# Loading the second copy of the edges as 112 and 15 rows instead of 127 in a two-layer graph kernel

### What is the reference?

```python
edge_index = jnp.stack([src, dst])
# layer 0: gather, add a vector per edge type, sum per destination, GRU cell
msg = h[edge_src] + relvectors[edge_rel]
red = jax.ops.segment_sum(msg, edge_dst, num_segments=h.shape[0])
x = _layernorm(x + _gru_cell(red, h, w_ih, w_hh, b_ih, b_hh), axis=-1)
# layer 1: the other way round, sums per source, scaled by degree
deg_rsqrt = jax.lax.rsqrt(deg)
vals = deg_rsqrt[src] * deg_rsqrt[dst]
msgs = vals[:, None] * (x @ W.T)[dst]
x = _layernorm(x + jax.ops.segment_sum(msgs, src, num_segments=N), axis=-1)
```

### What does the change do?

The 127 whole rows of each of the three arrays are loaded by two transfers, of rows 0 to 111 and 112 to 126, and the last row by a third as before. That makes 9 transfers for 6, each counting the semaphore on by 16, so the two waits for it go from 96 to 144. Bytes, addresses and the order of the queue are otherwise the same.

```diff
 FULL = E // P
+SPLIT = REAL_P // 16 * 16
 REST = E - FULL * P
...
             for t, a in ((dst_i, dst), (src_i, src), (typ_i, etype)):
-                sp.dma_start(t[0:REAL_P, :], a[0:REAL_P * C].rearrange("(p c) -> p c", c=C)).then_inc(s_edges, 16)
+                for p, z in ((0, SPLIT), (SPLIT, REAL_P)):
+                    sp.dma_start(t[p:z, :], a[p * C:z * C].rearrange("(p c) -> p c", c=C)).then_inc(s_edges, 16)
                 sp.dma_start(t[REAL_P:REAL_P + 1, 0:REAL_C],
                              a[REAL_P * C:E].rearrange("(p c) -> p c", p=1)).then_inc(s_edges, 16)
...
-                dve.wait_ge(s_edges, 96)
+                dve.wait_ge(s_edges, 144)
                 prepare()
...
-            dve.wait_ge(s_edges, 96)
+            dve.wait_ge(s_edges, 144)
             dve.wait_ge(s_bias, 3)
             prepare_second()
```

### What did one profiled run look like?

How to read it: one execution, slowest core, us unless ns; L and a number is a source line. 1 busy time by engine, 2 the same in 40 slices (tenths; PEclk the granted TensorE clock), 3 DMA queues, 4 the chain that set the end, 5 groups by cost and what they waited for, 6 DMA issues and landing times.

```text
span 2285.3 us, 42580 instructions
## 1 busy us (share of the span) xinstructions
PE 1952.7 (85%) x9408; PEld 1477.3 (65%) x9408; DVE 1715.0 (75%) x3013; ACT 908.9 (40%) x3068; POOL 1611.7 (71%) x1763
## 2 busy tenths in 40 slices
PE   2689989799999989999946889798887998777996
PEld 1567767567777767777725667576665776565885
DVE  5299998999999967888856777577866876444676
ACT  0100000246666544444435776176724776000123
POOL 6577777777777767776307777777777777777772
PEclk7889999899999999999968999999999999999998
DMA  4344444444444456665515333333333333333334
GB/s 137 91 132 142 153 146 145 131 141 143 142 141 141 141 158 184 192 187 180 187 56 169 106 105 106 105 105 106 106 105 105 104 107 105 104 106 105 106 104 154
DMA packets 133583, 296.05 MB, mean 130 GB/s; under 512 B 30854, under 2 KB 67232, under 8 KB 133366
## 3 DMA queue, kind: packets, MB, share of 16 engines
q0 software_dynamic: 79872, 218.21, 33.2%
q10 hardware_dynamic: 36800, 58.47, 7.5%
q1 hardware_dynamic: 16694, 16.78, 2.3%
HBM read 261.34 MB, written 32.00 MB: 128 GB/s over the span
## 4 chain that ended last, share of the span: by engine, by line
PE 38%; POOL 18%; issue 14%; DMA 11%; DVE 9%; SPq 4%; DVEq 3%; ACT 1%; POOLq 0%; ACTq 0%
PE ps L1635 23%; POOL rows L556 18%; DMA rows<-gdram,ids 9%; PE ps L1831 4%; SPq L410 2%; PE ps L1833 2%; PE ps L1851 2%; PE ps L1789 2%; DVE sums L848 2%; PE ps L1699 1%; PE ps L1821 1%; SPq L426 1%; DVE sums L911 1%; PE ps L1781 1%; DVEq L753 1%
## 5 line engine op out<-in xcount | busy, mean ns | idle before, releaser
L1635 PE MATMUL ps<-rows,onehot 128*128 x5632 | 1355.6, 394 | 219.3 <-SPq L417 142.8
L1635 PEld LDWEIGHTS ps<-rows,onehot 128*128 128x128 f32 x5632 | 1060.7, 193 | 449.6 <-issue 277.6
L556 POOL DMA_INDIRECT rows<-in_x_dram,ids x832 | 797.5, 959 | 284.9 <-issue 238.7
L556 POOL DMA_INDIRECT rows<-gdram,ids x832 | 787.9, 947 | 252.3 <-issue 209.2
L831 DVE TENSOR_TENSOR sums<-sums,ps 128x256 f32 x400 | 167.1, 418 | 340.1 <-PE ps L1635 325.9
L802 DVE SCALAR_TENSOR_TENSOR onehot<-tkey,node_p,ps 128x512 f32<-128x512 f32 x403 | 297.9, 739 | 9.9 <-issue 7.7
L848 DVE TENSOR_TENSOR sums<-ps,sums 128x800 f16<-128x800 f32 (+1 forms) x156 | 215.4, 1414 | 1.2 <-issue 1.2
L746 DVE SCALAR_TENSOR_TENSOR onehot<-tkey,node_p,ps 128x1024 f32<-128x1024 f32 x154 | 195.7, 1271 | 1.8 <-DVE steps_i L725 1.0
L1408 ACT ACTIVATE rows<-rows,a 128x208 f16<-128x208 f16 x312 | 116.2, 454 | 192.4 <-DVE rows L740 192.4
L1362 ACT COPY sums<-ps 128x256 f32<-128x256 f32 x49 | 18.3, 373 | 339.1 <-PE ps L1691 325.7
L1408 ACT ACTIVATE wT<-rows,a 128x208 f16<-128x208 f16 x312 | 116.1, 454 | 92.5 <-DVE rows L740 92.5
(11 more groups left out here) (281 smaller groups left out, 1986.2 us busy)
## 6 DMA issues: line engine op xcount, KB each, us to landing
xpd<-sums ACTq DMA_DIRECT2D x48, 384.0 KB, 3.3
sums<-xpd ACTq DMA_DIRECT2D x48, 384.0 KB
rows<-in_x_dram,ids POOLq DMA_INDIRECT x832, 2.8
rows<-gdram,ids POOLq DMA_INDIRECT x832, 2.8
xt<-in_x_dram ACTq DMA_DIRECT2D x96, 128.0 KB, 2.3
gdram<-sums ACTq DMA_DIRECT2D x48, 128.0 KB
out_dram<-sums SPq DMA_DIRECT2D x5, 896.0 KB
sums<-gdram SPq DMA_DIRECT2D x4, 896.0 KB
```

What stands on the lines that cost most here:

```text
L556: pool.indirect_dma_start(rows[:, at:at + D], None, source, bass.IndirectOffsetOnAxis(ap=ids[:, p, s * h + k:s * h + k + 1], axis=0)).then ...
L1635: prod = M.matmul(ps[:, h, 0:width], onehot[:, u % U, k, :], rows[:, bass.ds(at + k * stride, width)], start=(k == 0), stop=(k == q - 1))
```

### How fast was the old version?

| | |
|---|---|
| runs (3) | median 2290.62 us, 2290.11 to 2294.85 |
| profiled execution, its own time | 2287.15 us |
| its span | 2285.3 us |
| mean granted TensorE clock | 0.958 |
| busy: PE, DVE, POOL, ACT | 85%, 75%, 71%, 40% |
| chain that ended last | PE 38%, POOL 18%, issue 14%, DMA 11%, DVE 9%, SPq 4% |

### Did it help?

The kernel now needs 0.83% less time.

| | before | after |
|---|---|---|
| median of the runs (4 and 4) | 2291.91 us (2290.11 to 2294.85) | 2273.06 us (2271.46 to 2275.31) |
| profiled execution, its own time | 2287.15 us | 2275.31 us |
| span | 2285.3 us | 2273.4 us |
| mean granted TensorE clock | 0.958 | 0.958 |

The ratio is 0.9917, with a 95% interval of 0.9900 to 0.9934: faster by 18.9 us between the medians, but by only 11.8 us between the two profiled executions.

A forecast was written before the change was run, and what follows sets the result against it. Layer 0 up to 383 us was taken as bound by GpSimd's rate of issue, so only its two stops count: 12.73 + 3.50 = 16.2 us, 2290.62 - 16.2 = 2274.4 us; range 2266 to 2282, 8 in 10 or a little more.

The forecast's parts named there:

- GpSimd's two stops: GpSimd's waits of 13.03 and 3.80 us for a free ring place both go: 12.73 + 3.50 = 16.2 us gained.
- the second stop: GpSimd's 3.80 us wait until 140.42 us, for step 9 to end; it goes, gaining 3.50 us.
- step 20: TensorE's walk in layer 0: its wait for a group to land grows from 0.75 to about 6 us.
- The loads: SP's queue at the start: the split loads spread, 1.27 MB takes 3.8 us, SP reaches the ring at 14 to 21 us.
- Step 0: First step of TensorE's walk: moves from 68.44 to about 41.4 us, bound by VectorE's one-hots, 27.0 us earlier.
- Steps 1 to 9: TensorE's early walk: step 5 waits until 76.1 us, step 7 comes 21.7 us earlier, step 9 ends at 117.9.
- Steps 42 and 48: Later steps of TensorE's walk: gathers still end their waits, so both move by 16.2 us, no more and no less.
- Everything behind: From step 48 on, counts, placing, GRU and layer 1 are shifted as they are: 2287.15 - 16.2 = 2270.9 us profiled.
- A: Rival: all of the consumer's gain counts, the end moves by 21.7 to 27.0 us, to 2263.6 to 2268.9; 6%.
- B: Rival: half the gain, from late gathers, a remaining second stop or a cold stretch; 8 to 13 us; 14%.
- C: Rival: the split loads don't spread in SP's queue, so no difference, 2290.6 to 2293.6 us; 6%.
- D: Rival: TensorE's clock stays at 1.2 GHz from step 20 to 42, the end 40 us later, 2330; 2%.

The follow-up runs named there:

- e2: The kernel before without the second copy of the edges, its six loads left out; 2272.51 us, ratio 0.9910.
- e3: The changed kernel with the loads split into 113 and 14 rows instead of 112 and 15; 2286.66 us, ratio 0.9977.
- e1: The changed kernel run again with no edit; 2273.83 us, ratio 0.9916 against the kernel before.
- e5: The kernel before run again with no edit, for a second profile; one run, 2293.08 us, span 2291.2 us.
- e4: The changed kernel with only dst_i split, src_i and typ_i loaded as 127 rows again; 2272.38 us, ratio 0.9919.
- e7: The changed kernel with VectorE's clearing of half of sums0 moved to GpSimd and the weights loaded later; 2277.62 us, ratio 0.9940.
- e9: The changed kernel with VectorE's clearing and before_16 copy behind the handing over of the indices, weights loaded after dst; 2278.26 us, ratio 0.9948.
- e6: The kernel before with its three one-row loads first and the three unsplit 127-row loads last; 2272.72 us, ratio 0.9917.

### Why was the prediction right?

Forecast 2274.4 us with 16.2 us of gain; measured 2273.06 us with 18.9. Right in sign, in the time within its range, and in the main cause, GpSimd's two stops; the size of the second stop, the clock at step 5 and the reading of step 20 were wrong. By its own steps:

- **The loads.** The 112-row loads spread (SP is free at 14.9 us; the estimate was 14 to 21) and cost nothing (e2). e3 showed that it is the number of rows and not the cut.
- **Step 0** was forecast for 41.4 us and came at 41.72, bound by the one-hots as told.
- **Steps 1 to 9.** Step 5 was to wait until 76.1 us and hold nothing up by the clock; it started at 74.63 and ran cold, 6.07 us at a granted clock of 0.64. The prediction put that at nothing without a reason, although it has 2.98 us of waiting lower the clock at step 42. Step 7 came at 87.72 (forecast 87.0), step 8 at 98.01 (96.9). The end of step 9 was forecast for 117.9 and was 120.4, as the products before it ran at a granted clock of 0.50 for 5.23 us (0.71 over 3.74 us before); that is still 3.3 us before GpSimd wants the place at 123.75 (forecast 123.9). So from step 9 on TensorE was 19.1 us ahead and not 21.7.
- **The two stops.** They went. 12.73 + 3.50 = 16.2 us was forecast; GpSimd's group 12 is 16.7 us earlier. The remainder of 0.5 us lies in a few gathers near 115 to 125 us that took up to 1.39 us each in the first profile.
- **The term that was mis-sized** is the second stop: "3.80 - 0.30 = 3.50 us". It came from one execution in which the products behind step 8 warmed up early, which is 1.5 us of the difference to the second profile. In the second profile of before it is 6.51 - 0.30 = 6.2 us and the first 13.37 - 0.30 = 13.1, together 19.3. Against that profile, GpSimd's group 12 in the changed one is 19.4 us earlier, and step 151 too. The 18.9 us between the medians lie near this end. The interval of that one ratio, 15.1 to 22.9 us, holds 16.2 too; but the means of all 14 runs of the changed kernel and all 36 of the kernel before beside them are 18.9 us apart as well, give or take 1.2, and 19.0, 19.0 and 19.1 in the three sets taken one by one. The two profiles cannot say how often each value of the stop occurs.
- **Step 20** was forecast to wait about 6 us and doesn't wait for a group at all. The 0.75 us in the earlier trace rows, put down to L417, was no wait for a gather: steps that nobody holds up show a gap of the same length there (0.71, 0.74, put down to "issue"). The last gather of group 14 had been issued at 189.31 us, and such a gather lands in about 3. The group that landed at 202.5 us, just then, was 15, and step 20 doesn't need it: in the changed kernel the step starts at 183.54 us, while GpSimd is still issuing the last gather of group 15 (182.71 to 183.66). By the prediction's own words this is one of its signs of being wrong, that a step it names no longer waits for a gather. This error cost nothing in the sum, as the real catches are steps 42 and 48.
- **Steps 42 and 48** do wait for gathers, 3.24 and 4.89 us. Step 42 moved by 16.9 us, as much as GpSimd. "Both move by 16.2 us, no more and no less" was too neat for step 48: a slow landing (4.42 us; 2.95 in e1) and a cold step took 2.7 us back in that profile, hence 14.0 us at step 151. e1 kept 17.1 us.
- **Everything behind** is shifted as it is: 13.95 us at step 49, 14.00 at step 151. By the end of the span 11.9 us were left. e5 shows that a kernel differs from itself by 5.9 us, so single spans can't tell 12 from 18.
- **The rivals.** A's farther end, in which each us of step 0 counts, is excluded by e4. Against its nearer end, TensorE's own advance, speaks the trace: that advance is 19.1 us at step 20 and shrinks to 16.9 us at step 42, behind waits for gathers, where GpSimd is 16.6 ahead. No run delays the gathers and leaves TensorE alone up to step 20; e7 comes nearest, with step 20 2.1 us and group 12 5.2 us later and the end 3.8 to 5.5. B's late start is excluded by e2, C by SP's timeline, and D by the steps 20 to 41, which all took 3.93 us or less, and by the mean granted clock, 0.958 in both.

### What carries over to other kernels?

Where a short transfer sits in a queue for 10 or 20 us, look at the one in front of it, and try a number of rows like 112 in place of one like 127 or 113, or at least put such a load last in its queue. Then size the gain at what runs without a stop behind it, here GpSimd's gathers, and not at the first step that comes earlier: 27 us on step 0 were worth 17 to 19, and the 20 us of e4 were worth the same. A stop that enters the sum should be read from two executions.

### What did the hardware show that I had not expected?

- A 5.95 us clearing by VectorE held a gather that GpSimd was issuing for 6.54 us instead of 1.12 (e9), and an 11.42 us clearing by GpSimd held a small copy of VectorE for 13.54 us (e7), which takes 0.16 us with no clearing on GpSimd beside it (e9) and 1.20 us behind the shorter clearing of the kernel before. Two clearings side by side showed no such holding: VectorE's took 5.95 us beside GpSimd's in the kernel before and 5.95 us without it in e9.
- A queue's blocked time depends on the order of its loads: the same six loads held SP until 67.72 us or, in another order, 45.70 (e6).
